# An edge pass, a join and a node pass: earlier first gathers, and the join's coefficients and scaling moved

### What is the reference?

```python
h = layernorm(x); hv = h.reshape(n, 12, 64)
ft = einsum('nhd,od->nho', hv, W)
a1, a2 = sum(ft * attn_l, -1), sum(ft * attn_r, -1)
e = leaky_relu(a1[src] + a2[dst], 0.2)
w = exp(e - segment_max(e, dst)[dst])
alpha = w / segment_sum(w, dst)[dst]
agg = segment_sum(alpha[:, :, None] * ft[src], dst)
x = x + relu(agg + einsum('nhd,od->nho', hv, W_res))
# second layer, over the nodes; six class tokens have their own small experts and gates
x = x + (gelu(layernorm(x) @ W1 + b1) @ W2 + b2)
```

### Which lines change?

The edge numbers' first gathers no longer wait for the initial store of the row table; the scatters of the first seven chunks are issued later, with those of chunks 14 to 20. The comparison of the chunks' end rows is done in step 8 of the edge pass. The table goes through DRAM on ScalarE's queue, once its last group is there, and VectorE works out the coefficients in three of the last five steps of the edge pass. The last and first rows are multiplied by their coefficients in row layout (a row on a partition); only the keep coefficients are spread over the features, and a scan per 128 features joins the rows. All transposes back, two halves of chunks, are scaled and added as rows. In the second pass GpSimd's first gather alone waits for the corrected rows; before, VectorE and GpSimd as a whole did. The scratch buffers of the join get other places in SBUF. The diff, cut to its core:

```diff
             sp.dma_start(cb_sb[:], chunk_base).then_inc(l_fix, 16)
+            sp.dma_start(row_i, dst_ends.rearrange("(o n) e -> o n e", o=1).to_broadcast([P, 2, EC])).then_inc(l_fix, 16)
+            sp.dma_start(sel_sb, sel_heads).then_inc(l_fix, 16)
...
 
-            sp.wait_ge(s_ecol, EC)
-            sp.wait_ge(s_txd, EC)
-            sp.wait_ge(s_ag, 2 * EC)
-            sp.dma_start(row_i, dst_ends.rearrange("(o n) e -> o n e", o=1).to_broadcast([P, 2, EC])).then_inc(l_fix, 16)
-            sp.dma_start(sel_sb, sel_heads).then_inc(l_fix, 16)
-            sp.wait_ge(s_tab, NG)
-            sp.dma_start(tab_d, tab[:]).then_inc(d_tab, 16)
-            sp.wait_ge(d_tab, 16)
-            for k in range(G):
-                sp.dma_start(tb.rearrange("h (g k) n -> h g k n", k=G)[:, :, k, :],
-                             tab_d[k * HEADS:(k + 1) * HEADS]).then_inc(l_tab, 16)
             for u in range(G):
                 sp.wait_ge(d_agg[u], 16 * (EC // G))
             sp.dma_start(o_last, tail_v[:, :, P - 1, :]).then_inc(d_last, 16)
-            for u in range(2):
-                sp.wait_ge(d_scat[u], 16 * (EC // 2))
+            sp.wait_ge(d_scat_first, 16 * G)
+            sp.wait_ge(d_scat[0], 16 * (EC // 2 - G))
+            sp.wait_ge(d_scat[1], 16 * (EC // 2))
 
...
 
         @block.gpsimd
         def _(pool):
-            pool.wait_ge(d_rowinit, 16)
...
                         pool.indirect_dma_start(xd_ring[:, i, :], None, x,
                                                 bass.IndirectOffsetOnAxis(e_slot[:, e, k, 1:2], 0)).then_inc(d_ge[i], 16)
-                        pool.indirect_dma_start(row_d, bass.IndirectOffsetOnAxis(e_slot[:, e, k, 2:3], 0),
-                                                e_slot[:, e, k, 3:4], None, bounds_check=NP - 1, oob_is_err=False)\
-                            .then_inc(d_scat[e], 16)
+                        if isinstance(b, int) and c == G:
+                            pool.wait_ge(d_rowinit, 16)
+                        if isinstance(b, int) and BODY <= c < BODY + G:
+                            pool.indirect_dma_start(row_d, bass.IndirectOffsetOnAxis(e_all[:, i, 2:3], 0),
+                                                    e_all[:, i, 3:4], None, bounds_check=NP - 1, oob_is_err=False)\
+                                .then_inc(d_scat_first, 16)
+                        if not isinstance(b, int) or c >= G:
+                            pool.indirect_dma_start(row_d, bass.IndirectOffsetOnAxis(e_slot[:, e, k, 2:3], 0),
+                                                    e_slot[:, e, k, 3:4], None, bounds_check=NP - 1, oob_is_err=False)\
+                                .then_inc(d_scat[e], 16)
...
-            pool.wait_ge(s_frow, NC)
-            pool.wait_ge(d_last, 16)
             pool.wait_ge(d_first, 32)
+            pool.wait_ge(s_cte, 1)
+            pool.tensor_tensor(o_first.rearrange("p n (h d) -> p n h d", h=HEADS),
+                               o_first.rearrange("p n (h d) -> p n h d", h=HEADS),
+                               coef_t[:, :, 2, :][:, :, :, None].to_broadcast([EH, 2, HEADS, DH]), ALU.mult)\
+                .then_inc(s_ofirst, 1)
             for n in range(2):
+                pool.wait_ge(s_frow, n + 1)
                 pool.indirect_dma_start(agg_d, bass.IndirectOffsetOnAxis(idx_i[:, n:n + 1], 0),
                                         fix_rows[:, n, :], None).then_inc(d_fix, 16)
-            pool.wait_ge(d_fix, 32)
...
                         pool.wait_ge(s_base, tb_ + 1)
+                        if isinstance(b, int) and tb_ == 0:
+                            pool.wait_ge(d_fix, 32)
...
+            act.wait_ge(s_tab, NG)
+            act.dma_start(tab_d, tab[:]).then_inc(d_tab, 16)
+            act.wait_ge(s_txd, EC)
+            act.wait_ge(s_ag, 2 * EC)
+            act.wait_ge(d_tab, 16)
+            for k in range(G):
+                act.dma_start(tb.rearrange("h (g k) n -> h g k n", k=G)[:, :, k, :],
+                              tab_d[k * HEADS:(k + 1) * HEADS]).then_inc(l_tab, 16)
             act.wait_ge(s_gap, 1)
             nc.scalar.activation(gap, gap, ACT.Exp).then_inc(s_gexp, 1)
-            for j in range(NC):
-                w = j % 2
-                act.wait_ge(s_ftr, j + 1)
-                at_least(act, s_fixt, j - 1)
-                nc.scalar.activation(coef_b[:, w, :, :].rearrange("p (a b) e -> p a b e", a=2),
-                                     ps[:, 2 * w:2 * w + 2, 0:2 * EC].rearrange("p a (b e) -> p a b e", e=EC),
-                                     ACT.Copy).then_inc(s_cfe, 1)
-                act.wait_ge(s_ftb, j + 1)
-                nc.scalar.activation(fix_rows[:, :, j * P:(j + 1) * P],
-                                     ps[0:EH, 6 + w, 0:2 * P].rearrange("p (n f) -> p n f", n=2), ACT.Copy)\
-                    .then_inc(s_frow, 1)
+            act.wait_ge(s_keep, 1)
+            nc.scalar.activation(keep_b.rearrange("p (a b) e -> p a b e", b=2),
+                                 ps[:, 3:6, 0:2 * EC].rearrange("p a (b e) -> p a b e", e=EC), ACT.Copy).then_inc(s_keb, 1)
...
+            pe.wait_ge(s_coef, 1)
+            for a in range(3):
+                for n in range(2):
+                    last = nc.tensor.transpose(ps[0:EH, 7, (3 * n + a) * HEADS:(3 * n + a + 1) * HEADS],
+                                               coef[:, a + 1, n * EH:(n + 1) * EH], ident[0:HEADS, 0:HEADS])
+            last.then_inc(s_ctp, 1)
+            pe.wait_ge(l_fix, 48)
+            pe.wait_ge(s_eo, EC)
+            for j in range(NC):
+                last = nc.tensor.matmul(ps[:, 3 + j // 2, j % 2 * EC:(j % 2 + 1) * EC], sel_sb[:, j * P:(j + 1) * P],
+                                        coef[:, 0, :], start=True, stop=True)
+            last.then_inc(s_keep, 1)
+            pe.wait_ge(s_olast, 1)
+            for j in range(NC):
+                for n in range(2):
+                    last = nc.tensor.transpose(ps[:, j // 2, j % 2 * EC + n * EH:j % 2 * EC + (n + 1) * EH],
+                                               o_last[:, n, j * P:(j + 1) * P], ident[0:EH, 0:EH])
+                last.then_inc(s_ftr, 1)
             for n in range(2):
+                for j in range(NC):
+                    pe.wait_ge(s_fixt, NC if n else j + 1)
+                    last = nc.tensor.transpose(ps[0:EH, 6 + j // 4 if n == 0 else j // 4, j % 4 * P:(j % 4 + 1) * P],
+                                               chain_o[:, j, n * EH:(n + 1) * EH], ident[:])
+                last.then_inc(s_ftb, 1)
...
-                        at_least(dve, d_scat[q % 2], 16 * G * (b + q // 2))
+                        at_least(dve, d_scat[q % 2], 16 * G * b)
...
+                    if isinstance(b, int) and c == 8:
+                        dve.wait_ge(l_fix, 48)
+                        link_up(V.tensor_copy(row_f, row_i))
+                        V.tensor_tensor(eq_f, dstbf[:], row_f[:, 0, :], ALU.is_equal).then_inc(s_eqf, 1)
+                        link_up(V.memset(link, 0.0))
+                        link_up(V.tensor_tensor(link[:, 1:EC], row_f[0:HEADS, 0, 1:EC], row_f[0:HEADS, 1, 0:EC - 1],
+                                                ALU.is_equal))
+                        link_up(V.tensor_tensor(g_f, row_f[0:HEADS, 0, :], row_f[0:HEADS, 1, :], ALU.is_equal))
+                        link_up(V.tensor_tensor(g_f, g_f, link, ALU.mult))
+                        link_up(V.tensor_scalar(pens[:, 0, :], g_f, 1.0, BIG, ALU.subtract, ALU.mult))
+                        link_up(V.tensor_scalar(pens[:, 1, :], link, 1.0, BIG, ALU.subtract, ALU.mult))
+                        dve.wait_ge(s_cnt, 1)
+                        link_up(V.tensor_tensor(idx_f[:], ps[0:EH, 6, 0:2], cb_sb[:], ALU.add))
+                        V.tensor_copy(idx_i[:], idx_f[:]).then_inc(s_idx, 1)
...
+                    if isinstance(b, int) and c == EC + 16:
+                        m_f, m_l, s_f, s_l = (tb[:, :, n] for n in range(4))
+                        m_old, m_new = m_run[:, 0:EC], m_run[:, 1:EC + 1]
+                        t_old, t_new = t_run[:, 0:EC], t_run[:, 1:EC + 1]
+                        link_up(V.memset(m_run, 0.0))
+                        link_up(V.memset(t_run, 1.0))
+                        dve.wait_ge(l_tab, 16 * G)
+                        link_up(V.tensor_tensor_scan(m_new, pens[:, 0, :], m_l, -BIG, ALU.add, ALU.max))
+                        link_up(V.tensor_tensor(gap[:, 0, :], m_old, m_new, ALU.subtract))
+                        link_up(V.tensor_tensor(gap[:, 1, :], m_l, m_new, ALU.subtract))
+                        link_up(V.tensor_tensor(gap[:, 2, :], m_old, pens[:, 1, :], ALU.add))
+                        link_up(V.tensor_tensor(coef[:, 0, :], gap[:, 2, :], m_f, ALU.max))
+                        link_up(V.tensor_tensor(gap[:, 2, :], m_old, coef[:, 0, :], ALU.subtract))
+                        link_up(V.tensor_tensor(gap[:, 3, :], m_f, coef[:, 0, :], ALU.subtract))
```

(117 more changed lines are left out.)

### Where does the old version spend its time?

One profiled execution on the slowest core, in us unless ns is written; L12 is line 12 of the kernel. 1 busy time (PEld: TensorE's weight loads), 2 busy tenths in 40 slices (PEclk: granted clock), 3 DMA queues, 4 the chain that ended last, 5 costly groups with the idle time before them and its releaser, 6 DMA issues.

```text
span 3069.4 us, 73149 instructions
## 1 busy us (share of the span) xinstructions
PE 2888.0 (94%) x22476; PEld 2664.2 (87%) x22476; DVE 2489.3 (81%) x5800; ACT 1855.1 (60%) x3188; POOL 2100.2 (68%) x1999
## 2 busy tenths in 40 slices
PE   2899999999999995699999999999999999999998
PEld 2888888888888883699999999999999999999996
DVE  4599999999999965688888888888887888788883
ACT  1566666666666650566666666666666666666662
POOL 6566666666666600688878787787877877778782
PEclk9899999999999996799999999999999999999998
DMA  8799988888887714699888888888888888888873
GB/s 174 151 219 213 216 220 216 221 219 216 215 216 217 209 78 164 202 333 319 312 288 311 283 302 283 290 294 290 293 280 285 295 277 291 277 276 291 275 256 121
DMA packets 246687, 758.71 MB, mean 247 GB/s; under 512 B 78899, under 2 KB 81203, under 8 KB 246291
## 3 DMA queue, kind: packets, MB, share of 16 engines
q1 hardware_dynamic: 176644, 545.08, 50.3%
q0 software_dynamic: 69312, 209.33, 29.7%
q10 hardware_dynamic: 432, 0.62, 0.1%
HBM read 623.04 MB, written 232.17 MB: 279 GB/s over the span
## 4 chain that ended last, share of the span: by engine, by line
PE 30%; DMA 8%; issue 6%; POOL 4%; DVE 3%; POOLq 0%; DVEq 0%; ACT 0%; ACTq 0%
PE ps L827 9%; PE ps L806 9%; DMA arena<-agg_scratch,nrow 8%; PE ps L818 7%; PE ps L693 4%; DVE ps L1131 2%; POOL arena L535 1%; POOL arena L555 1%; POOL r_n L563 1%; PE ps L848 1%; DVE bn L1159 0%; POOL arena L547 0%; PE ps L836 0%; DVE arena L1136 0%; POOLq L79 0%
## 5 line engine op out<-in xcount | busy, mean ns | idle before, releaser
L642 ACT ACTIVATE arena<-ps 128x768 f32<-128x768 f32 x392 | 317.7, 810 | 524.7 <-PE ps L693 524.6
L827 PE MATMUL ps<-wr_bd,arena 128*128 128x128 f32 x4704 | 601.0, 278 | 34.8 <-DVE arena L1136 34.0
L827 PEld LDWEIGHTS ps<-wr_bd,arena 128*128 128x128 f32 x4704 | 565.4, 194 | 42.7 <-issue 27.8
L806 PE MATMUL ps<-arena,w_sb 128*96 128x128 f32 x4704 | 583.8, 274 | 0.0
L806 PEld LDWEIGHTS ps<-arena,w_sb 128*96 128x96 f32 x4704 | 541.2, 165 | 0.0
L693 PE MATMUL ps<-ident,arena 128*128 128x128 f32 x3528 | 491.5, 276 | 40.0 <-issue 27.9
L1131 DVE SCALAR_TENSOR_TENSOR ps<-ps,r_n,arena 128x768 f32<-128x768 f32 x392 | 401.5, 1024 | 153.1 <-DMA arena<-agg_scratch,nrow 87.6
L555 POOL DMA_INDIRECT arena<-agg_scratch,nrow x392 | 439.5, 1121 | 78.6 <-issue 75.6
L1120 DVE TENSOR_TENSOR arena<-arena,ps 128x768 f32<-128x768 f32 x392 | 366.3, 935 | 147.5 <-PE ps L818 95.3
L693 PEld LDWEIGHTS ps<-ident,arena 128*128 128x128 f32 x3528 | 405.7, 142 | 77.0 <-issue 71.9
L535 POOL TENSOR_SCALAR arena<-csr_neg,mv,r_n 128x768 f32<-128x768 f32 x392 | 385.6, 984 | 52.7 <-POOL r_n L563 43.2
(11 more groups left out here) (196 smaller groups left out, 5381.8 us busy)
## 6 DMA issues: line engine op xcount, KB each, us to landing
arena<-in_x SPq DMA_DIRECT2D x196, 768.0 KB, 6.3
arena<-in_x_cols SPq DMA_DIRECT2D x392, 384.0 KB, 4.4
out<-arena SPq DMA_DIRECT2D x195, 768.0 KB, 5.3
agg_scratch<-arena SPq DMA_DIRECT2D x196, 384.0 KB, 6.7
arena<-in_x,e_slot POOLq DMA_INDIRECT x392, 5.9
arena<-agg_scratch,nrow POOLq DMA_INDIRECT x392, 6.5
row_scratch<-e_slot POOLq DMA_INDIRECT x196
nrow<-row_scratch SPq DMA_DIRECT2D x196, 1.0 KB, 7.6
```

What stands on the lines that cost most here:

```text
L806: last = nc.tensor.matmul(ps[0:HID, bank, v * P:(v + 1) * P], w1_sb[:, i, :], t2[:, v, i * P:(i + 1) * P], start=(i == 0), stop=(i == NC - 1))
L827: last = nc.tensor.matmul(pair(1)[:, i * P:(i + 1) * P], xt_ring[:, g, i * P:(i + 1) * P], wr_bd[:], start=True, stop=True)
```

### What were the times without the change?

| what | value |
|---|---|
| profiled execution, its own time | 3071.25 us |
| span of the trace | 3069.4 us |
| TensorE busy | 2888.0 us, 94% |
| VectorE, GpSimd, ScalarE busy | 2489.3, 2100.2, 1855.1 us |
| first transposes of the edge pass | 58.32 us |
| steady edge pass, 400 to 1000 us | TensorE busy 600.00 of 600 us |
| last aggregate of the edge pass ends | 1174.80 us |
| TensorE starts the join's first matmuls | 1202.09 us, behind VectorE's coefficients |
| node pass, 1300 to 3000 us | TensorE busy 1662.24 of 1700 us, granted clock 0.99 |
| TensorE busy, 1160 to 1200 us | 8.59 of 40 us |

### Faster or slower?

The kernel now needs 0.94% more time.

The kernel after takes 3100.86 us (median of 10 runs) against 3069.79 us before (10 runs): a ratio of 1.0094, 95% interval 1.0071 to 1.0117, so 0.9% slower and clear of noise. One of the ten runs after was a slow one (5393.06 us, granted clock 0.779), and the ratio leaves it out. The profiled execution took 3100.22 us, its span is 3098.4 us.

The account below looks back on a forecast made before the run. Both long passes were taken as held by TensorE, so only the start and the join could gain: 3069 - 12.5 - 29.5 = 3027 us, range 3015 to 3042; chances: faster 0.95, same 0.04, slower 0.01.

Parts of the forecast that it names:

- the start: Before the first transposes: gathers start behind the edge numbers, seven scatters fewer ahead of the power; 13.6 us, counted as 12.5.
- the join: From last aggregate to second pass's first gather: 27.4 us behind an aggregate about 10 us later; gather near 1212.5, 29.5 gained.
- once TensorE is full again nothing differs: In both long passes, TensorE is busy 98% or more, so no time changes outside the start and the join.
- seven scatters: At the start, seven scatters fewer ahead of the power, at 1.03 + 0.30 us each, give 9.3 us.
- crowding: At the start, gathers issued every 2.6 us crowd the DMA engines; with VectorE's row comparisons, 13.6 us becomes 12.5.
- The coefficients in the tail: Edge pass's tail: some 12.4 us of small VectorE operations, each of three steps hiding about 0.8; last aggregate about 10 later.
- Storing the last rows and reading them back: In the join, behind the last aggregate: store and its landing 6 us, loading the last rows 4.5.
- scaling: In the join, after the last rows are loaded: scaling takes 1.9 us, estimated from like operations.
- transposes and scans: In the join, after the scaling: transposes and scans take 5.5 us, estimated from like operations.
- The way back and the row operations: In the join, after transposes and scans: back and the four row operations take 5 us.
- The stores and their landing: End of the join: two indirect stores with landing, 3.3 us after the second's issue as before, take 4.5 us.
- The strongest way to no gain: Second pass: a new phase lengthens stretches waiting 8 to 9 us for gathers by more than 42 us; then 3075 us.

### Why was the prediction wrong?

It forecast 3027 us from two gains, 12.5 us at the start and 29.5 at the join, and said that once TensorE is full again nothing differs. The measured time is 3100.9 us. Both gains came; what failed is the term that stood at nothing, the long edge pass between them.

- **The step that failed: "once TensorE is full again nothing differs".** It held for what the instructions do, and not for where they stand. The change puts the join's row comparisons ahead of VectorE's edge loop, which moves the loop 11 instructions on in its program. From then on VectorE waits 5.4 us at the head of each of 11 turns (59.7 us in all) while instruction packets arrive; TensorE stands for 4.4 us each time (48.6 in 11) and then, in the turn looked at, ran its first matmuls at a granted clock of 0.58, 2.07 us for two that took 1.02 some 7 us later. The edge pass up to its tail became 71.9 us longer, 6.5 a turn. That is the main cause, and it is shown from both sides: the kernel before with nothing but 11 idle one-element memsets, whose values nobody reads, ahead of the loop took 3137.8 us where it takes 3067.8 beside it (+70), and the changed kernel with idle memsets that put its loops elsewhere (called below: with the loops' place mended) took 3024.5 us, 0.986 of before where without them it takes 1.009. With 109 memsets instead of 11 the old kernel took 3068.1, so it isn't their number. That the place of the loop is the cause is shown by these runs; that VectorE waits there for its own instructions is read from the packets, five more on the instruction queue for each wait, and which places are bad stays open.
- **The start was right.** Eleven chunks of gathers before the first power, seven of them without their scatter, and no wait for the table's store: forecast 12.5 us, measured 12.9 (first transposes at 45.46, from 58.32). The first gather went 3.4 us earlier, at 8.25, for a forecast of 4.3, and the eleven chunks took 33.3 us instead of 42.5: 9.2 us less, where seven scatters were counted at 9.3. The 1.1 us that the forecast took off for crowding did not show in the chunks, and that made up for the first gather, which gained less than forecast. The row comparisons ran while VectorE waited for that power. VectorE still idled 5.24 us after them, so they cost no time of their own, only their place in the program.
- **The coefficients in the tail were right.** They were forecast as some 12.4 us of small VectorE operations in the last steps of the edge pass, and the last aggregate 10 us later. The operations took 12.2 us; the tail became 11.3 us longer, 9.2 with the loop's place mended. TensorE's clock in the tail differed from run to run and was in no term. The two matmuls of 512 columns in a step took 1.10 us or, at half speed, 2.04: some steps were at half speed before too, more of them in the kernel after (mean granted clock 0.83 and 0.67), and in the changed kernel with its loops' place mended only those behind the first block of coefficients (0.74).
- **The join behind the last aggregate was somewhat long.** Forecast 27.4 us up to the node pass's first gather; measured 30.1 and, with the loops' place mended, 30.0, where 67.3 were needed before. Storing the last rows and reading them back took 9.5 us for the 10.5 I had, scaling 1.8 for 1.9, transposes and scans 3.8 for 5.5. Two terms were too short. The way back and the row operations took 7.4 us for 5, since VectorE stood 3.05 us until GpSimd had scaled the first rows, which took 2.76. The stores and their landing took 7.6 for 4.5: the gather went 6.4 us after the second store was issued, where the kernel before needed 3.3 for this landing. The forecast's own terms put the gather at 1212.2, not 1212.5, which changes nothing.
- **The sum of what it did foresee stands, in part by luck.** The changed kernel with the loops' place mended took 3024.5 us against a forecast of 3027. The join was 2.6 us longer than forecast and the node pass, forecast to stay as it was, 3.4 us shorter; these cancel. The range of 3015 to 3042 and the chance of 0.95 for faster were drawn around the known terms alone; they held nothing for the program's layout.
- **The strongest way to no gain was the wrong one.** The forecast looked for a loss in the node pass's waits for gathers, which a new phase would make longer; the node pass became 4.1 us shorter.

The trace of before held a hint that was passed over: at the head of each turn of its node loop VectorE waited 4.4 us and ScalarE 3.7 (43.7 and 37.4 us in ten turns) for nothing that the profile showed. A kernel whose loops pay that in one place can come to pay it in another when anything ahead of them grows.

### What carries over to other kernels?

When instructions are added or removed ahead of a hardware loop, compare the waits marked "issue" at the first line of the loop's body, and the packets of the instruction queues, before judging the change by its time: here the layout cost 72 us and hid a gain of 43: with VectorE's loops of both kernels in places without waits (109 memsets in the old one, 60 and 69 in the changed one) the times are 3068.1 and 3024.5. A loop of about 300 instructions on one engine was free or cost 6.5 us a turn, by 11 instructions of place; a few idle instructions where the engine waits anyway move it. Test it so on both kernels, since a change may as well have been made to look good by luck of place.

### What did the runs show of the hardware?

Where VectorE's loops began and ended in its program, in instructions, and whether it waited at their heads:

```
edge loop: 412-725 no    423-735 yes   423-736 yes   483-795 no    521-834 no
node loop: 1522-1898 yes 1503-1879 no  1533-1909 yes 1631-2007 no  (twice)
```

The node loop changed sides as well, in the other direction: after the change, with 19 instructions fewer ahead of it, VectorE no longer waits there, nor does ScalarE, whose loop moved by 6 (784 to 778). All ten placements fit one reading, which isn't tested further: instructions are held in blocks of 128 (packets of 8 KB, if an instruction has 64 bytes, as in the built program), a loop that touches three blocks stays, and one that touches four is fetched anew in part, for one and the same small offset of VectorE's program. The Trainium skill (Runtime: NRT & Kernel Launch, "Instruction fetch mechanics") tells of refills in blocks of 256 instructions and of a window of two. The edge loop's five placements fit that as well. The node loop's don't with that offset: from 1522 to 1898 it would lie within two such blocks, and it waited. There the measurement decides, as far as this reading goes. The packets speak for the smaller block too: they are of 8 KB, and each of the eleven waits goes with five more of them, 55 in all (93 packets on this queue after against 38 with the loops' place mended, 203 with 11 memsets in the old kernel against 148 without), an odd number.

In the node pass VectorE's waits cost little: with them gone (109 memsets) the old kernel's time stayed the same. TensorE waited at the head of its own node loop in both kernels (25.2 us in ten turns before, 27.3 after); whether that is what hides the others' waits was not tried.
